# Second group's results loaded as 2 KB a token into the old h area, output stores moved to another queue, and the stores of the first group reordered among the loads

## The chip, the cores and the metric

One NeuronCore of one Trainium2 chip runs the whole program. The metric is the time of one execution on the device, in microseconds (us); lower is better. TensorE is called PE, VectorE DVE, ScalarE ACT, GpSimd POOL and SyncE SP; SPq and POOLq are the instruction streams from which SP and POOL issue transfers.

## The reference, cut to what matters

3125 nodes of 256 numbers go through a three-layer graph network, added to a mixing block, and then through a mixture of experts: each token chooses the two best of eight experts, and their outputs are added with weights.

```python
def _moe(tokens, router_w, w1, b1, w2, b2):
    logits = tokens @ router_w.T
    rw, re = jax.lax.top_k(jax.nn.softmax(logits, axis=-1), 2)
    rw = rw / jnp.maximum(rw.sum(-1, keepdims=True), 1e-12)
    combine = jnp.zeros((N, E)).at[jnp.arange(N)[:, None], re].set(rw)
    out = tokens
    for e in range(E):
        h = gelu(tokens @ w1[e] + b1[e], approximate=False)
        y = h @ w2[e] + b2[e]
        out = out + combine[:, e:e + 1] * y
    return out

xn = _layernorm(x)
x = x + gnn(xn, edges) + mix(xn)
x = x + _moe(_layernorm(x))        # _moe returns its tokens too
```

## The kernel before, in words

The graph layers and the mixing block take the first 900 us and are not touched. The change lies in the experts' stage, from about 905 us on.

**Tiles, groups, units.** The 3125 tokens are 25 tiles of 125. Tiles 0 to 11 are the first group, 12 to 24 the second. Once a group's experts are chosen, POOL scatters every token's row twice into a DRAM tensor sorted by expert (`scatter`, L2149). The sorted rows are cut into units of 128 rows that all use one expert: 31 units (0 to 30) for the first group, 33 (31 to 63) for the second.

**A unit's way.** SP loads unit q into one of six slots of `xs` (`load_unit`, L610). PE's turn q does three things in this order: it transposes unit q (`unit_T`, L1016), does the first product of unit q-1 (`unit_1`, L1026) and the second product of unit q-2 (`unit_2`, L1037). DVE copies the expert's weights (L1592) and adds the bias to the second product, writing y(q) to one of 24 slots of `ys` (`unit_y`, L1606). `ys` lies in the area HsA, which held h of the graph layers before.

**First group's results.** SP stores y(q) to `ys_dram` (`store_unit`, L614). When all 31 stores have landed, POOL gathers for every tile of the first group the two results of its tokens (`gather`, L2164, two transfers a tile) into one of four slots of `yg`. DVE adds them with their weights (`combine`, L1627 and L1628); `combine_beside` does tile i of the first group after y(38), y(40), y(42), y(44), y(46), y(48), y(51), y(53) and so on. The gather of tile t waits until tile t-4 is combined.

**Second group's results.** From unit 31 on POOL itself scatters y(q) to `y_dram` at the place of its token and choice (`unit_out`, L2169). In POOL's stream these alternate with the gathers: two gathers, one `unit_out`, twelve times, then the other 21. When all have landed, SP loads each tile's results straight (`load_results`, L626, 120 rows and then 5 rows, because 125 rows in one transfer are split badly over the DMA engines), again into the four slots of `yg`, so that the load of the fifth tile waits for the combine of the first. Loads and output stores (`store_out`, L630, 125 rows in one transfer) share SP's stream.

**Order of SP's stream.** It is written out by hand: load q, then store q-4. Load 31 is the first of the second group and waits until the scatters of that group have landed. Store 30 therefore follows load 34.

Of the kernel before, what the change touches and what calls it, by code (L numbers as in the profile page):

```python
# [34 lines left out]
def units_of(tiles):  # L35

    return (2 * tiles * P_TOK + N_EXP * 127) // 128


def graph_block_kernel(nc, x, src, dst, gW1, gb1, gW2, gb2, geps, ggamma, gbeta,  # L40
                       w_qkv, b_qkv, norm_g, norm_b, w_fc1, b_fc1, w_fc2, b_fc2,
                       router_w, e_w1, e_b1, e_w2, e_b2_rows, out, h_dram, acc_dram, xs_drams, ys_dram, y_dram):
    fp32 = mybir.dt.float32
# [4 lines left out]
    ALU = mybir.AluOpType  # L48
# [3 lines left out]
    N, D = x.shape  # L52
# [4 lines left out]
    P = 125  # L57
    NT = N // P
# [18 lines left out]
    GROUPS = [(sum(TOKEN_GROUPS[:g]), n) for g, n in enumerate(TOKEN_GROUPS)]  # L77
    UNITS = [units_of(n) for n in TOKEN_GROUPS]
    group_of = [g for g, n in enumerate(TOKEN_GROUPS) for _ in range(n)]
    unit_base = [sum(UNITS[:g]) for g in range(len(GROUPS))]  # L80
    unit_group = [g for g, n in enumerate(UNITS) for _ in range(n)]
    NUNIT = sum(UNITS)
    UW = 4 * D + KD
    XS, YS, YG, YB = 6, 24, 4, 11

    ctx = ExitStack()
    with ctx:
        ctx.enter_context(nc.allow_non_contiguous_dma(reason="biases as columns, a few hundred elements"))

        def sb(name, shape, dt=fp32):  # L90
            return ctx.enter_context(nc.sbuf_tensor(name, shape, dt))

        def sem(name):
            return ctx.enter_context(nc.semaphore(name))

        def sems(name, n=2):
            return [ctx.enter_context(nc.semaphore(f"{name}{i}")) for i in range(n)]
# [8 lines left out]
        HsA_area = sb("HsA", [128, NT, 2, D], fp16)  # L106
# [7 lines left out]
        def carve(area, at=0, end=None):  # L114
            where = [at]
            end = area.shape[1] if end is None else end

            def take(parts, *shape, dt=fp32):
                n = 1
                for d in shape:  # L120
                    n *= d
                words = n if dt in (fp32, i32) else (n + 1) // 2
                v = area[0:parts, where[0]:where[0] + words]
                where[0] += words
                assert where[0] <= end, (where, end)
                if dt != fp32:
                    v = v.bitcast(dt)[:, 0:n]
                if len(shape) == 2:
                    v = v.rearrange("p (a b) -> p a b", a=shape[0])
                if len(shape) == 3:  # L130
                    v = v.rearrange("p (a b c) -> p a b c", a=shape[0], b=shape[1])
                return v
            return take
# [23 lines left out]
        hrow = rows_area[0:P, :].rearrange("p (t d) -> p t d", t=NT)  # L157
# [4 lines left out]
        def table(j, n, i):  # L162
# [7 lines left out]
        x_all = tokens[0:P, :].rearrange("p (t d) -> p t d", t=NT)  # L170
# [37 lines left out]
        wts = take(P, 2, NT)  # L208
# [5 lines left out]
        ys = take(128, YS, D)  # L214
        to = take(128, YS, dt=i32)

        spare = carve(tTt.rearrange("p a k n -> p (a k n)"))(128, UNITS[1])


# [30 lines left out]
        base = take(P, 2, D)  # L250
# [56 lines left out]
        yg = take(P, YG, 2, D)  # L307
# [46 lines left out]
        u_ld, u_st = sems("u_ld", XS), sems("u_st", -(-UNITS[0] // YB) + -(-UNITS[1] // YB))  # L354
        u_T, u_xT, u_w, u_m1, u_g, u_m2, u_y = (sem("u_T"), sem("u_xT"), sem("u_w"), sem("u_m1"), sem("u_g"), sem("u_m2"),
                                                sem("u_y"))
        y_ld, y_back, y_acc, x_out = sems("y_ld", YG), sems("y_back", YG), sem("y_acc"), sem("x_out")
        q_go, q_mlp, q_moe = sem("q_go"), sem("q_mlp"), sem("q_moe")
        q_w, q_z, q_tab, q_iota, q_idx, q_oh, q_mm, q_add = (sem("q_w"), sem("q_z"), sem("q_tab"), sem("q_iota"), sem("q_idx"),
                                                             sem("q_oh"), sem("q_mm"), sem("q_add"))  # L360
# [57 lines left out]
        def tile_cols(t, n=1):  # L418
            return slice(t * P, (t + n) * P)
# [26 lines left out]
        def st_block(q):  # L446

            g = unit_group[q]
            nth = (q - unit_base[g]) // YB
            return u_st[nth + (-(-UNITS[0] // YB) if g else 0)], 16 * min(YB, UNITS[g] - nth * YB)  # L450

        def group_end(t):
            g = group_of[t]
            return g if t == GROUPS[g][0] + GROUPS[g][1] - 1 else None

        def own(eng, s):

            count, at = [0], {}

            def mark(i, k=None):  # L460
                count[0] += 1
                at[k] = count[0]
                i.then_inc(s, 1)
                if k is None:
                    eng.wait_ge(s, count[0])

            def after(k):
                eng.wait_ge(s, at[k])
            return mark, after
# [10 lines left out]
        WIDE = 120  # L480
# [10 lines left out]
        def _(sp):  # L491
# [52 lines left out]
            for j in range(NT):  # L544
                at = sp.value_load(start_i[0:1, j:j + 1], min_val=0, max_val=E - WIN)
# [66 lines left out]
            def store_unit(q):  # L612
                sp.wait_ge(u_y, q + 1)
                sp.dma_start(ys_dram[q * 128:(q + 1) * 128, :], ys[:, q % YS, :]).then_inc(st_block(q)[0], 16)  # L614

            y_rows = y_dram[0:2 * P * GROUPS[1][1], :].rearrange("(k n) d -> n k d", k=2)

            def load_results(t):

                at = (t - GROUPS[1][0]) * P  # L620
                if t == GROUPS[1][0]:
                    for q in range(unit_base[1], NUNIT, YB):
                        sp.wait_ge(*st_block(q))
                sp.wait_ge(y_acc, t - YG + 1)
                for r in (slice(0, WIDE), slice(WIDE, P)):
                    sp.dma_start(yg[r, t % YG, :, :], y_rows[at + r.start:at + r.stop, :, :]).then_inc(y_back[t % YG], 16)  # L626

            def store_out(t):
                sp.wait_ge(y_acc, t + 1)
                sp.dma_start(out[tile_cols(t), :], x_all[:, t, :]).then_inc(x_out, 16)  # L630

            for q in range(NUNIT):
                load_unit(q)
                if 0 <= q - 4 < UNITS[0]:
                    store_unit(q - 4)
            for t in range(GROUPS[0][1]):
                store_out(t)
            for t in range(GROUPS[1][0], NT):
                load_results(t)
                if t - GROUPS[1][0] >= YG - 1:  # L640
                    store_out(t - YG + 1)
            for t in range(NT - YG + 1, NT):
                store_out(t)
            sp.wait_ge(g_bad, 1)
            slow = sp.value_load(bad[0:1, 0:1], min_val=0, max_val=1)
            sp.wait_ge(x_out, 16 * NT)


            with sp.If(slow):
# [516 lines left out]
        def _(dve):  # L1166
            v = nc.vector
            mark, after = own(dve, v_own)
            step = mark
# [58 lines left out]
            for a in range(KD):  # L1228
                for hh in range(2):
                    r = slice(hh * HD, (hh + 1) * HD)  # L1230
# [387 lines left out]
            def combine(t):  # L1618
                if t == GROUPS[group_of[t]][0]:
                    weights(group_of[t])  # L1620
                if t < GROUPS[1][0]:
                    dve.wait_ge(y_ld[t % YG], 32 * (t // YG + 1))
                else:
                    dve.wait_ge(y_back[t % YG], 32 * ((t - GROUPS[1][0]) // YG + 1))
                dve.wait_ge(t_acc, t + 1)
                acc = x_all[:, t, :]
                step(v.scalar_tensor_tensor(acc, yg[:, t % YG, 0, :], wts[:, 0, t:t + 1], acc, ALU.mult, ALU.add))  # L1627
                v.scalar_tensor_tensor(acc, yg[:, t % YG, 1, :], wts[:, 1, t:t + 1], acc, ALU.mult, ALU.add).then_inc(y_acc, 1)  # L1628

            def combine_beside(q):  # L1630

# [86 lines left out]
            for t in range(GROUPS[1][0], NT):  # L1718
                combine(t)
# [77 lines left out]
        def _(act):  # L1797
            a = nc.scalar
            mark, after = own(act, a_own)
# [15 lines left out]
            for b in range(KD):  # L1815
                for hh in range(2):
                    r = slice(hh * HD, (hh + 1) * HD)
# [128 lines left out]
            for turn in range(TURNS):  # L1946
# [30 lines left out]
                for q in units_due(turn):  # L1977
# [4 lines left out]
                    if 0 <= q - 14 < NT:  # L1982
                        tok_acc(q - 14)

            act.wait_ge(g_bad, 1)
            slow = act.value_load(bad[0:1, 0:1], min_val=0, max_val=1)
            with act.If(slow):
# [23 lines left out]
        def _(pool):  # L2011
            g = nc.gpsimd
            mark, after = own(pool, p_own)
# [5 lines left out]
                            pattern=[[-1, 128]], channel_multiplier=1).then_inc(s_const, 1)  # L2019
# [16 lines left out]
            for t in range(NT):  # L2036
# [10 lines left out]
                            pattern=[[1, 128]], channel_multiplier=-1).then_inc(w_pool, 1)  # L2047
# [39 lines left out]
            step = mark  # L2087
# [35 lines left out]
            def token_constants():  # L2123
                pool.wait_ge(g_bad, 1)

                first, n = GROUPS[1]
                g.iota(hrow[:, first:first + n, D:D + 1], pattern=[[P, n], [0, 1]], base=0, channel_multiplier=1,
                       allow_small_or_imprecise_dtypes=True)
                g.memset(euler[:, :], math.e)
                g.iota(iota_q[:, :], pattern=[[1, QM]], base=0, channel_multiplier=0, allow_small_or_imprecise_dtypes=True)  # L2130
                g.memset(trie[:, :], 1.0).then_inc(s_clear, 1)
                pool.wait_ge(s_clear, 3)
                g.affine_select(out=trie[:, :], in_=trie[:, :], compare_op=ALU.is_gt, fill=0.0, base=0,
                                pattern=[[1, 128]], channel_multiplier=-1).then_inc(r_pool, 1)
                pool.wait_ge(r_pool, 1)
# [15 lines left out]

            def second_rows(first, n):
                ids = tok[:, first:first + n, D:D + 1]
                mark(g.tensor_scalar(ids, ids, float(P * GROUPS[1][1]), None, ALU.add))


            def gather(t):
# [49 lines left out]
            first, n = GROUPS[1]  # L2207
# [87 lines left out]
```

## Time and profile before

| | |
|---|---|
| median of three runs | 1145.73 us (1145.24 to 1151.39) |
| the profiled execution's own time | 1142.72 us |
| its span, first to last instruction | 1141.0 us |
| PE busy | 1005.1 us (88%) |
| DVE, POOL, ACT busy | 681.3, 455.4, 375.3 us |
| DMA engines, mean over the span | 58 GB/s |

Times of rows count from the start of the span. The span is 1.7 us shorter than the execution's own time, and that execution was 3.0 us faster than the median of the three other runs.

### The profile page before, as it was taken

How to read it: one execution, taken by the hardware profiler on the slowest of the kernel's cores; microseconds unless marked ns; L12 is line 12 of the kernel's file. 1: busy time of each engine (PE TensorE's matmuls, PEld its weight loads, DVE VectorE, ACT ScalarE, POOL GpSimd, SP SyncE). 2: the span in 40 equal slices, each digit the busy share in tenths (PEclk: the TensorE clock that was granted, in tenths of full speed). 3: DMA queues.
4: the chain of work that ended last, by engine and by line, in shares of the span. 5: the costliest groups of instructions: out<-in, count | busy, mean ns of one | idle time of the engine just before them, and what ended most of it. 6: DMA issues, size and time to landing. Idle time of an engine off the chain costs nothing.

```text
span 1141.0 us, 20689 instructions
## 1 busy us (share of the span) xinstructions
PE 1005.1 (88%) x7153; PEld 764.0 (67%) x7153; DVE 681.3 (60%) x1664; ACT 375.3 (33%) x1102; POOL 455.4 (40%) x635
## 2 busy tenths in 40 slices
PE   7999999789999999997898999999988988898840
PEld 5688987567888888854465467556655667787730
DVE  7565356778999999422476234237754575456634
ACT  3332322344555555512132022102211132564410
POOL 7275554200243443324243123123337524728770
PEclk9899999899999999999999899999998998999985
DMA  8300120004330000000500000310003203654455
GB/s 208 133 12 1 12 58 17 23 2 172 104 47 1 2 2 1 2 1 1 143 1 1 1 1 1 122 60 1 1 3 97 72 10 90 177 146 139 131 163 176
DMA packets 77070, 66.62 MB, mean 58 GB/s; under 512 B 28665, under 2 KB 73093, under 8 KB 76882
## 3 DMA queue, kind: packets, MB, share of 16 engines
q1 hardware_dynamic: 65906, 51.34, 15.8%
q0 software_dynamic: 11056, 13.90, 4.6%
q8 instruction: 61, 1.00, 0.4%
q14 instruction: 47, 0.39, 0.1%
HBM read 40.72 MB, written 32.81 MB: 64 GB/s over the span
## 4 chain that ended last, share of the span: by engine, by line
PE 57%; DVE 14%; POOL 10%; issue 7%; ACT 5%; DMA 4%; SPq 2%; DVEq 0%; POOLq 0%; ACTq 0%
PE bank L919 18%; PE bank L811 5%; PE bank L824 5%; PE bank L1026 4%; PE bank L952 4%; PE bank L1037 4%; PE bank L895 4%; PE bank L938 3%; POOL xs_rows L2149 2%; DMA arena<-xs_rows 2%; DVE arena L1402 2%; PE bank L788 2%; POOL work L2108 2%; DMA arena<-y_rows 2%; POOL small L2025 1%
## 5 line engine op out<-in xcount | busy, mean ns | idle before, releaser
L895 PE MATMUL bank<-arena,HsA 125*128 125x250 fp8e4 (+1 forms) x1200 | 160.5, 274 | 0.0
L919 PE MATMUL bank<-arena,tokens 125*128 125x500 fp8e4 (+2 forms) x700 | 143.8, 357 | 0.0
L919 PE MATMUL bank<-arena,HsA 125*128 125x500 fp8e4 (+2 forms) x700 | 143.0, 356 | 0.0
L2024 POOL TENSOR_SCALAR small<-small 125x1 f32<-125x1 f32 x75 | 26.8, 358 | 260.3 <-DVE small L1445 189.8
L1878 ACT ACTIVATE arena<-bank 125x500 fp8e4<-125x500 f32 (+1 forms) x175 | 95.2, 551 | 82.7 <-PE bank L876 81.4
L895 PEld LDWEIGHTS bank<-arena,HsA 125*128 125x128 f16 x1200 | 109.8, 97 | 15.2
L919 PEld LDWEIGHTS bank<-arena,tokens 125*128 125x128 f16 x700 | 68.2, 98 | 62.2 <-issue 4.2
L1402 DVE TENSOR_TENSOR arena<-arena 128x1024 f16<-128x1024 f16 x150 | 107.8, 735 | 2.0 <-PE bank L876 1.6
L919 PEld LDWEIGHTS bank<-arena,HsA 125*128 125x128 f16 x700 | 68.5, 100 | 59.5 <-issue 2.3
L1439 DVE TENSOR_TENSOR work<-bank,rows_area 125x256 f32<-125x256 f32 x75 | 31.7, 423 | 113.2 <-PE bank L952 112.3
L2099 POOL TENSOR_TENSOR small<-small 125x1 f32<-125x1 f32 x50 | 29.0, 580 | 151.2 <-DVE small L1448 151.0
L952 PE MATMUL bank<-work 128*125 128x256 f32 x300 | 79.8, 388 | 10.8 <-ACT work L1889 10.7
L1900 ACT ACTIVATE rows_area<-work 125x256 f32<-125x256 f32 x75 | 31.3, 417 | 172.5 <-DVE work L1455 131.1
L1889 ACT ACTIVATE work<-bank,small 128x125 f32<-128x125 f32 x150 | 46.2, 360 | 114.7 <-PE bank L938 114.6
L1026 PE MATMUL bank<-arena 128*128 128x128 f32 x512 | 71.3, 283 | 13.8 <-ACT arena L1935 6.8
L876 PE MATMUL bank<-arena 128*128 128x125 f16 x625 | 64.2, 220 | 19.0 <-DVE arena L1402 14.9
L938 PE MATMUL bank<-zT,work 128*128 128x125 f32 x600 | 79.5, 276 | 0.0
L938 PEld LDWEIGHTS bank<-zT,work 128*128 128x128 f32 x600 | 76.3, 192 | 4.3
L2149 POOL DMA_INDIRECT xs_rows<-rows_area,work x50 | 65.6, 1313 | 31.4 <-issue 27.1
L1026 PEld LDWEIGHTS bank<-arena 128*128 128x128 f32 x512 | 63.6, 195 | 19.2 <-ACT arena L1935 9.9
L824 PE MATMUL bank<-arena 128*125 128x256 f32 x300 | 75.1, 398 | 1.3 <-DVE tokens L1298 1.3
L811 PE MATMUL bank<-arena 128*128 128x125 f32 x600 | 71.9, 276 | 0.0
(266 smaller groups left out, 1847.6 us busy)
## 6 DMA issues: line engine op xcount, KB each, us to landing
xs_rows<-in_x SPq DMA_DIRECT2D x2, 3125.0 KB
arena<-xs_rows SPq DMA_DIRECT2D x33, 128.5 KB, 2.7
arena<-in_L_ffn_w SPq DMA_DIRECT2D x16, 256.0 KB, 3.9
arena<-xs_rows SPq DMA_DIRECT2D x31, 128.0 KB, 3.6
ys_rows<-HsA SPq DMA_DIRECT2D x31, 128.0 KB
h_rows<-rows_area SPq DMA_DIRECT2D x5, 625.0 KB
acc_rows<-tokens SPq DMA_DIRECT2D x5, 625.0 KB
tokens<-acc_rows SPq DMA_DIRECT2D x5, 625.0 KB
```

What stands on the lines that cost most here:

```text
L811: i = mm(o, lhsT=fc1[:, k, m * 128:(m + 1) * 128], rhs=hmT[:, t % 2, k, :], start=(k == 0), stop=(k == KD - 1))
L824: i = mm(bank[f2_bank(t)][0:P, 0:D], lhsT=gT[:, t % 2, k, :], rhs=fc2[:, k, :], start=(k == 0), stop=(k == KF - 1))
L876: i = mm(bank[2 + n % 2][:, tile_cols(ii)], lhsT=oh[:, n % 2, ii, :], rhs=oh[:, n % 2, 4 + ii, 0:P], start=True, stop=True)
L895: ins = mm(bank[4 + f][:, 0:w * P], lhsT=HsA[:, i, part, f * 128:(f + 1) * 128], rhs=table(at, w, i), start=(i == 0 and part == 0), stop=( ...
L919: ins = mm(bank[b][:, 0:w * P], lhsT=hs_of(l)[:, i, part, f * 128:(f + 1) * 128], rhs=table(at, w, i), start=(i == 0 and part == 0), stop= ...
L938: i = mm(bank[6][:, tile_cols(m)], lhsT=W1[:, k, m * 128:(m + 1) * 128], rhs=zT[:, k, tile_cols(t)], start=(k == 0), stop=(k == KD - 1))
L952: i = mm(bank[7][0:P, 0:D], lhsT=tTs[:, n % 2, k, :], rhs=W2[:, k, :], start=(k == 0), stop=(k == KD - 1))
L1026: i = mm(bank[1 + q % 2][:, m * 128:(m + 1) * 128], lhsT=wcur[:, q % 3, k * D + m * 128:k * D + (m + 1) * 128], rhs=xT[:, q % 2, k, :], st ...
L1402: v.tensor_tensor(oh[:, n % 2, :, :].rearrange("p c (n w) -> p c n w", w=2), pairs(Vd[:, j % 2, 8 * g:8 * g + 8, :], 64), in_pairs(iota1, ...
L1878: a.activation(table(j, 1, slice(4 * g, 4 * g + w)).rearrange("p j i d -> p (j i d)"), bank[2 + n % 2][0:P, 0:w * P], ACT.Copy, scale=0.12 ...
L1889: i = a.activation(tTs[:, n % 2, m, :], bank[6][:, tile_cols(m)], ACT.Relu, bias=b1c[:, m:m + 1], scale=8.0)
L2149: g.indirect_dma_start(out=xs_drams[n], out_offset=bass.IndirectOffsetOnAxis(ap=pos[:, k, t:t + 1], axis=0), in_=tok[:, t, 0:D + n], in_of ...
```

## The change

Three things are edited.

1. Each token's two results in `y_dram` now lie beside each other (row 2n+k in place of k*1625+n), so that a load reads 2 KB a token. The loads of the first twelve tiles of the second group go to HsA, where `ys` lay, and the thirteenth to slot 0 of `yg`; none of them waits for a combine any more. SP issues all 26 in a row. The 13 tiles have four semaphores (3, 3, 3 and 4 tiles), and a combine waits until all the tiles of its semaphore have landed.
2. The output stores of the second group move from SP's to ACT's stream, each as 120 and 5 rows.
3. SP's order of loads and stores around unit 31: load 30, stores 26, 27, 28, load 31, store 29, load 32, store 30, load 33 and so on. Up to load 29 it is as before.

```diff
-            y_rows = y_dram[0:2 * P * GROUPS[1][1], :].rearrange("(k n) d -> n k d", k=2)
+            y_rows = y_dram[0:2 * P * GROUPS[1][1], :].rearrange("(n k) d -> n (k d)", k=2)

             def load_results(t):
                 at = (t - GROUPS[1][0]) * P
-                if t == GROUPS[1][0]:
-                    for q in range(unit_base[1], NUNIT, YB):
-                        sp.wait_ge(*st_block(q))
-                sp.wait_ge(y_acc, t - YG + 1)
                 for r in (slice(0, WIDE), slice(WIDE, P)):
-                    sp.dma_start(yg[r, t % YG, :, :], y_rows[at + r.start:at + r.stop, :, :]).then_inc(y_back[t % YG], 16)
+                    sp.dma_start(both_results(t)[r, :, :].rearrange("p k d -> p (k d)"),
+                                 y_rows[at + r.start:at + r.stop, :]).then_inc(y_back[back_of[t]], 16)

+            def stores_behind(q):
+                if q == unit_base[1] - 1:
+                    return range(q - 4, unit_base[1] - 2)
+                if q >= unit_base[1] - 1:
+                    return [q - 2] if q - 2 < UNITS[0] else []
+                return [q - 4] if q >= 4 else []
+
             for q in range(NUNIT):
                 load_unit(q)
-                if 0 <= q - 4 < UNITS[0]:
-                    store_unit(q - 4)
+                for a in stores_behind(q):
+                    store_unit(a)
             for t in range(GROUPS[0][1]):
-                store_out(t)
+                sp.wait_ge(y_acc, t + 1)
+                sp.dma_start(out[tile_cols(t), :], x_all[:, t, :]).then_inc(x_out, 16)
+            for g in range(2):
+                for q in range(unit_base[g], unit_base[g] + UNITS[g], YB):
+                    sp.wait_ge(*st_block(q))
             for t in range(GROUPS[1][0], NT):
                 load_results(t)
-                if t - GROUPS[1][0] >= YG - 1:
-                    store_out(t - YG + 1)
-            for t in range(NT - YG + 1, NT):
-                store_out(t)
...
+            def both_results(t):
+                at = t - GROUPS[1][0]
+                return yb[:, at, :, :] if at < YS // 2 else yg[:, at - YS // 2, :, :]
+            BACK = [GROUPS[1][0] + GROUPS[1][1] * k // 4 for k in range(5)]
+            back_of = {t: k for k in range(4) for t in range(BACK[k], BACK[k + 1])}
...
+            for t in range(GROUPS[1][0], NT):                  # ScalarE's stream
+                act.wait_ge(y_acc, t + 1)
+                for r in (slice(0, WIDE), slice(WIDE, P)):
+                    act.dma_start(out[t * P + r.start:t * P + r.stop, :], x_all[r, t, :]).then_inc(x_out, 16)
...
-                g.iota(hrow[:, first:first + n, D:D + 1], pattern=[[P, n], [0, 1]], base=0, channel_multiplier=1,
+                g.iota(hrow[:, first:first + n, D:D + 1], pattern=[[2 * P, n], [0, 1]], base=0, channel_multiplier=2,
...
-                mark(g.tensor_scalar(ids, ids, float(P * GROUPS[1][1]), None, ALU.add))
+                mark(g.tensor_scalar(ids, ids, 1.0, None, ALU.add))
```

## Rows read from the trace of the kernel before

**Rows 1.** The page's chain that ended last: shares of the span by engine.
```profile
PE 57%; DVE 14%; POOL 10%; issue 7%; ACT 5%; DMA 4%; SPq 2%; DVEq 0%; POOLq 0%; ACTq 0%
```

**Rows 2.** POOL's waits from 950 us on: total us, times, longest.
```profile
POOL arena L2164 <- DMA ys_rows<-HsA: 15.3, 1, 15.3
...
POOL arena L2164 <- DVE tokens L1628: 1.6, 1, 1.6
```

**Rows 3.** Timeline of POOL, 995 to 1112 us: start, duration, instruction, idle before.
```profile
1006.63 1.25 POOL L2149 DMA_INDIRECT xs_rows<-rows_area,work  x1 [0.30 <-issue]
1023.16 1.53 POOL L2164 DMA_INDIRECT arena<-ys_rows,work  x1 [15.28 <-DMA ys_rows<-HsA]
...
1041.63 1.22 POOL L2164 DMA_INDIRECT arena<-ys_rows,work  x1 [0.31 <-issue]
...
1072.55 1.63 POOL L2164 DMA_INDIRECT arena<-ys_rows,work  x1 [1.58 <-DVE tokens L1628]
...
1108.89 0.96 POOL L2169 DMA_INDIRECT y_rows<-HsA  x1 [0.30 <-issue]
```

**Rows 4.** Timeline of SP's stream, 1012 to 1021 us: loads are L610, stores L614.
```profile
1012.50 0.32 SPq L610 DMA_DIRECT2D arena<-xs_rows  x1
1014.59 0.32 SPq L614 DMA_DIRECT2D ys_rows<-HsA  x1
...
1016.93 1.44 SPq L610 DMA_DIRECT2D arena<-xs_rows  x1
...
1020.53 0.32 SPq L614 DMA_DIRECT2D ys_rows<-HsA  x1
```

**Rows 5.** Timeline of PE's transposes (L1016) and DVE's bias add (L1606), same stretch.
```profile
1015.70 0.38 PE L1016 MATMUL bank<-ident,arena 128*128 128x128 f32 x2
...
1016.11 0.42 DVE L1606 TENSOR_TENSOR HsA<-bank,arena 128x256 f32<-128x256 f32 x1 [0.40 <-PE bank L1037]
...
1017.68 0.38 PE L1016 MATMUL bank<-ident,arena 128*128 128x128 f32 x2
...
1020.08 0.42 DVE L1606 TENSOR_TENSOR HsA<-bank,arena 128x256 f32<-128x256 f32 x1 [0.41 <-PE bank L1037]
...
1020.13 0.44 PE L1016 MATMUL bank<-ident,arena 128*128 128x128 f32 x2 [0.30 <-DMA arena<-xs_rows]
```

**Rows 6.** All 64 unit loads (L610): from issue to landing.
```profile
DMA to landing us min/median/max: 2.0/3.1/4.7
```

**Rows 7.** Windows: length, busy (x) of PE, PEld, DVE, ACT, POOL, PEclk, DMA share, GB/s.
```profile
949.00:951.00 2.00, 0.21 (x1) 0.00 (x0) 1.78 (x7) 0.01 (x1) 0.00 (x0) 1.00 0.31 95
...
953.00:957.00 4.00, 4.00 (x25) 3.91 (x25) 2.29 (x12) 0.75 (x3) 0.97 (x1) 0.50 0.21 66
```

**Rows 8.** Timeline of PE: a first product before and after a gap.
```profile
947.29 1.06 PE L1026 MATMUL bank<-arena 128*128 128x128 f32 x8
...
954.68 1.91 PE L1026 MATMUL bank<-arena 128*128 128x128 f32 x8
```

**Rows 9.** Timeline of DVE: end of the combine of tile 0.
```profile
1039.64 0.48 DVE L1628 SCALAR_TENSOR_TENSOR tokens<-arena,zT,tokens 125x256 f32<-125x256 f32 x1
```

**Rows 10.** Timeline of SP's stream at the end: the first loads of results.
```profile
1111.41 2.95 SPq L626 DMA_DIRECT2D arena<-y_rows  x8
```

**Rows 11.** Timeline of DVE at the end: combines of tiles 12, 23 and 24.
```profile
1114.60 0.48 DVE L1627 SCALAR_TENSOR_TENSOR tokens<-arena,zT,tokens 125x256 f32<-125x256 f32 x1 [13.00 <-DMA arena<-y_rows]
1115.12 0.48 DVE L1628 SCALAR_TENSOR_TENSOR tokens<-arena,zT,tokens 125x256 f32<-125x256 f32 x1
...
1133.80 0.48 DVE L1627 SCALAR_TENSOR_TENSOR tokens<-arena,zT,tokens 125x256 f32<-125x256 f32 x1 [0.84 <-DMA arena<-y_rows]
...
1135.61 0.49 DVE L1627 SCALAR_TENSOR_TENSOR tokens<-arena,zT,tokens 125x256 f32<-125x256 f32 x1 [0.81 <-DMA arena<-y_rows]
```

**Rows 12.** Windows at the end, columns as above.
```profile
1113.00:1115.00 2.00, 0.00 (x0) 0.00 (x0) 0.41 (x1) 0.00 (x0) 0.00 (x0) 0.50 0.99 280
1121.00:1129.00 8.00, 0.00 (x0) 0.00 (x0) 3.85 (x9) 0.00 (x0) 0.00 (x0) 0.50 0.60 201
1133.00:1137.00 4.00, 0.00 (x0) 0.00 (x0) 1.94 (x4) 0.00 (x0) 0.00 (x0) 0.50 0.34 120
```

More of the change, by code:

```diff
@@ L215, in graph_block_kernel @@
         to = take(128, YS, dt=i32)
+        yb = HsA_area.rearrange("p t a d -> p (t a d)").bitcast(fp32)[0:P, 0:YS * D].rearrange("p (t k d) -> p t k d", k=2, d=D)
         spare = carve(tTt.rearrange("p a k n -> p (a k n)"))(128, UNITS[1])
@@ L356, in graph_block_kernel @@
                                                 sem("u_y"))
-        y_ld, y_back, y_acc, x_out = sems("y_ld", YG), sems("y_back", YG), sem("y_acc"), sem("x_out")
+        y_ld, y_back, y_acc, x_out = sems("y_ld", YG), sems("y_back", 4), sem("y_acc"), sem("x_out")
         q_go, q_mlp, q_moe = sem("q_go"), sem("q_mlp"), sem("q_moe")
@@ L625, in load_results @@
                 for r in (slice(0, WIDE), slice(WIDE, P)):
-                    sp.dma_start(yg[r, t % YG, :, :], y_rows[at + r.start:at + r.stop, :, :]).then_inc(y_back[t % YG], 16)
-            def store_out(t):
+                    sp.dma_start(both_results(t)[r, :, :].rearrange("p k d -> p (k d)"),
[6 more added lines that the diff above has]
+                return [q - 4] if q >= 4 else []
@@ L629, in store_out @@
+            for q in range(NUNIT):
+                load_unit(q)
+                for a in stores_behind(q):
+                    store_unit(a)
+            for t in range(GROUPS[0][1]):
                 sp.wait_ge(y_acc, t + 1)
                 sp.dma_start(out[tile_cols(t), :], x_all[:, t, :]).then_inc(x_out, 16)
-            for q in range(NUNIT):
-                load_unit(q)
-                if 0 <= q - 4 < UNITS[0]:
-                    store_unit(q - 4)
-            for t in range(GROUPS[0][1]):
-                store_out(t)
+            for g in range(2):
+                for q in range(unit_base[g], unit_base[g] + UNITS[g], YB):
+                    sp.wait_ge(*st_block(q))
@@ L638, in _ @@
             for t in range(GROUPS[1][0], NT):
                 load_results(t)
-                if t - GROUPS[1][0] >= YG - 1:
-                    store_out(t - YG + 1)
-            for t in range(NT - YG + 1, NT):
-                store_out(t)
             sp.wait_ge(g_bad, 1)
             slow = sp.value_load(bad[0:1, 0:1], min_val=0, max_val=1)
-            sp.wait_ge(x_out, 16 * NT)
+            sp.wait_ge(x_out, 16 * (GROUPS[0][1] + 2 * GROUPS[1][1]))
             with sp.If(slow):
@@ L1623, in combine @@
                 else:
-                    dve.wait_ge(y_back[t % YG], 32 * ((t - GROUPS[1][0]) // YG + 1))
+                    dve.wait_ge(y_back[back_of[t]], 32 * (BACK[back_of[t] + 1] - BACK[back_of[t]]))
                 dve.wait_ge(t_acc, t + 1)
                 acc = x_all[:, t, :]
-                step(v.scalar_tensor_tensor(acc, yg[:, t % YG, 0, :], wts[:, 0, t:t + 1], acc, ALU.mult, ALU.add))
-                v.scalar_tensor_tensor(acc, yg[:, t % YG, 1, :], wts[:, 1, t:t + 1], acc, ALU.mult, ALU.add).then_inc(y_acc, 1)
+                y2 = yg[:, t % YG, :, :] if t < GROUPS[1][0] else both_results(t)
+                step(v.scalar_tensor_tensor(acc, y2[:, 0, :], wts[:, 0, t:t + 1], acc, ALU.mult, ALU.add))
+                v.scalar_tensor_tensor(acc, y2[:, 1, :], wts[:, 1, t:t + 1], acc, ALU.mult, ALU.add).then_inc(y_acc, 1)
             def combine_beside(q):
```

## The prediction, made blind

> **What bounds the kernel now.** I read the page first. Its chain of waits is mostly PE [rows 1], as an average over the whole span; the edits lie in the last 130 us, so only that stretch counts. There I read POOL's waits, then POOL's timeline backwards from the end. The reader is to see a relay in it.
>
> - POOL issues its last scatter for the second group at 1006.63 and then stands still until 1023.16, 15.3 us, because the first group's stores have not landed [rows 2, 3].
> - From 1023.16 to 1109.85 (1108.89 + 0.96) POOL issues 24 gathers and 33 scatters of results almost without a gap. Its only later wait of note is 1.58 us before 1072.55, for a combine of DVE [rows 2, 3]: PE and DVE run close beside it, but from 1072.55 on issuing alone sets the time.
> - At 1111.41 the last scatter has landed and SP starts to load results [rows 10]. The tail from there to the span's end, 1141.0, is 29.6 us.
>
> So the end is: landing of store 30, plus 88.3 us in which POOL is the limit, plus the tail. One edit touches the start of this relay and two the tail.
>
> **Edit 3, SP's order: what it costs.** The last of the 31 stores, at 1020.53, is store 30 and follows load 34; counted back, load 31 is at 1012.50, store 27 at 1014.59, load 33 at 1016.93 [rows 4]. PE's transpose of unit 31 is at 1015.70, of 32 at 1017.68, of 33 at 1020.13; y(28) is ready at 1016.53 (1016.11 + 0.42) and y(30) at 1020.50 [rows 5].
>
> First, what is gained by letting stores go ahead of load 31's wait. Nothing: load 31 leaves at 1012.50, and store 27 behind it leaves 2.1 us later, when its own y is ready. Store 30 leaves 0.03 us after y(30) [rows 4, 5]. No store was held up.
>
> Now what is lost. In the new order load 31 stands behind store 28, which waits for y(28). But y(28) comes out of PE's turn 30, and turn 31 begins with the transpose of unit 31. The load can only be issued when PE already wants it. The same holds for load 32 behind store 29 and load 33 behind store 30. Load 34 and the rest follow at once, so it is three bubbles. Queued behind the waiting stores on SP are just these loads; who waits for them is PE, and through y(29) and y(30) again SP.
>
> Load 31 would leave at 1016.93, the place where load 33 leaves now. From that issue to the transpose is 3.20 us (1016.93 to 1020.13 [rows 4, 5]); all loads have 2.0, 3.1 and 4.7 as least, median and most [rows 6]. I take 3.2.
>
> - Transpose 31: 1020.1 in place of 1015.70, +4.4.
> - From transpose 32 to y(30) ready is 2.82 (1017.68 to 1020.50). With 0.4 between a store's release and the next load's issue (a store's issue takes 0.32 [rows 4]), one bubble turn lasts 2.82 + 0.4 + 3.2 = 6.4.
> - Transpose 32: 1026.5, +8.9. y(30) and store 30: +8.9.
> - Transpose 33: 1032.9, +12.8.
>
> With a landing of 2.0 these are +3.2, +6.5 and +9.2; with 4.7 they are +5.9, +11.9 and +17.3.
>
> PE's clock adds to it. [...] Each bubble here idles PE for about 4 us. [...] I take half, 0.9 a turn: 1.8 before store 30, 2.7 for PE as a whole. So POOL's gathers may start 10.7 late, and PE is 15.5 late (bounds 9.2 and 22.4, from the fastest landing at full clock and the slowest at half).
>
> Which lateness reaches the end? The gather of tile 4 starts at 1041.63 and needs the combine that ended at 1040.12 [rows 3, 9]: 1.5 us of slack. PE's, and so DVE's, lateness exceeds POOL's by 4.8, more than that slack. The gather at 1072.55 had no slack at all. After it everything is POOL's own issuing. I let the whole 15.5 through; nothing in PE's later turns waits on something that would now be early.
>
> **Edits 1 and 2, the tail: what they give back.** A tile's load now waits for a free slot of four, and the combines come every 1.81 us (1133.80 to 1135.61) though the two DVE instructions need 1.04, because DVE waits for data [rows 11]. With the loads nearly over, in 1133:1137, the DMA share is 0.34 at 120 GB/s [rows 12]: a third of the 16 engines, which is what five engines would show, and 125 = 5 x 25. While only 120-row loads are under way, in 1113:1115, the share is 0.99. So one store of 125 rows puts 25 KB on each of five engines, and the loads 18 KB on the same (8 rows of 2 KB, and one of the 5-row piece): 43 KB in 1.81 us, 42 ns a KB. The tail is bound by five busy engines, and the new stores of 120 and 5 rows bring that to 18 + 9 = 27 KB.
>
> The new tail starts at the same point of the relay. The first combine came 3.2 us after the first issue [rows 10, 11], of which 0.8 is data and 2.4 fixed. The last four tiles share a semaphore, so their first combine waits for all 13 loads; by then the busiest engines have moved 13 x 18 + 8 x 9 = 306 KB. At 42 ns a KB that is 12.9 us; at 57, which is 280 GB/s over 16 engines [rows 12], 17.4. Then come four combines (4.2) and what lies from the last combine to the span's end, 4.35 now (1136.65 to 1141.0), 4.65 with a second piece to issue. New tail: 2.4 + 12.9 + 4.2 + 4.65 = 24.2, or 28.7. It gives back 5.4 or 0.9. If DMA were no limit, DVE would be: first three tiles landed after 4.7, 13 combines in 13.5, end 4.65: 22.9, a gain of 6.7. I take 4.0, nearer the quick end because the engines ran at 42 ns for most of the tail. SP's 26 issues at 0.37 each (2.95 for 8 [rows 10]) are 9.6 us and hidden behind the data. The iota and the +1 cost what they cost now. Waiting for three tiles before the first combine costs some 1.5 us at the front and is in the sum.
>
> [...]
>
> **Sum.** +15.5 - 4.0 = +11.5 us against the profiled execution's 1142.72: 1154.2. That execution lies 3.0 under the median of the three runs, 1145.73; on the median it is 1157.2, and I give 1157.
>
> **Rivals.**
> 1. *Forecast, late loads outweigh the tail.* +11.5, own range +6 to +20. Chance 0.66.
> 2. *Lateness mostly absorbed.* The loads land in 2.0, the clock stays up, and only store 30's lateness, 6.5, reaches the end; the tail gives 4 to 6.7. Result 0 to +2.5, about 1147, within 0.5%. For it: the short landings exist [rows 6]. Against it: the gathers' wait for combines, with 1.5 us of slack and then none. With the cases between, chance 0.20.
> 3. *Faster: POOL makes the lateness up.* Its issues vary: a gather takes 1.22 at its quickest and 1.5 to 1.6 elsewhere, a scatter 0.96 [rows 3]. If all ran at the quick price with 0.30 between, 24 x 1.52 + 33 x 1.26 = 78.1 us in place of 86.7, 8.6 regained. It would take a POOL that is never held by DVE. With the least lateness, 6.5, and the tail's 4.0 the result is -6.1, about 1140. It decides once POOL regains more than the lateness less the tail's gain and 5.7, here 8.2; with the forecast's lateness nothing reaches that. Against it: PE will be later than POOL, so POOL waits more, not less. Chance 0.08.
> 4. *The tail gets no better*: all engines at 57 ns or slower, loads and stores in each other's way: +15 and above, about 1161. Chance 0.06, within slower.
>
> A change of under 0.5%, 5.7 us, can't be told from none here. Faster 0.08 (rival 3), same 0.20 (rival 2), slower 0.72. The range leaves out rival 3, the low edge of rival 2 and the far slow end: 1145 to 1166.
>
> **What would show it.** Right: loads 31, 32, 33 (L610) each just behind a store and about 6 us apart, PE idle for some 4 us before each of their transposes with DMA named as releaser, a granted clock of 0.50 in part of 1017 to 1037, POOL's long wait grown from 15.3 to about 26, a new or longer wait of a gather for a combine, and a tail of about 25 us with combines nearer 1.04 apart. Wrong: transposes 31 to 33 two microseconds apart as now; POOL's wait unchanged; or a tail under 20 us.

## The result and the profile after

The changed kernel takes 1154.31 us, the median of ten runs (1147.88 to 1161.54), against 1146.02 us for ten runs of the kernel before. The ratio is 1.0076 with a 95% interval of 1.0057 to 1.0094: slower by 0.8%, 8.3 us between the medians.

The two profiled executions differ by more, 1159.36 against 1142.72, because one lies above its median and the other below. Much of the gap opens ahead of what was changed: the first unit load is issued at 912.30 in the profile after and at 906.53 before, with the same work ahead of it, and by store 26, at the end of the part of SP's stream that both kernels share, the gap is 7.5 us (1019.50 against 1012.00). So I don't compare the spans, but stretches between two events on the experts' stage.

The chain of waits of the page looks almost as before, as [rows 1], and says nothing of the change:

```profile
PE 56%; DVE 13%; POOL 10%; issue 7%; ACT 5%; DMA 4%; SPq 3%; DVEq 0%; POOLq 0%; ACTq 0%
```

POOL's waits from 950 us on, in the kernel after, answer to [rows 2]:

```profile
POOL arena L2181 <- DMA ys_rows<-HsA: 30.8, 1, 30.8
...
POOL arena L2181 <- DVE tokens L1639: 4.7, 3, 2.2
```

The long wait for the first group's stores has doubled, and the gathers now wait three times for a combine. POOL's first scatter of a second group's result waits as well, for DVE to write y(31):

```profile
1046.17 1.03 POOL L2186 DMA_INDIRECT y_rows<-HsA  x1 [2.49 <-DVE HsA L1616]
```

Not all of the longer wait, 15.5 us more, is the new order: 10.9 of it lie between transpose 30 and store 30, and 4.6 ahead of transpose 30, where SP's stream is as before. In e1 below, which has the same order, the wait is 25.0. SP's stream shows where the 10.9 come from, as [rows 4]; loads are L620, stores L624:

```profile
1019.50 4.28 SPq L624 DMA_DIRECT2D ys_rows<-HsA  x3
1023.95 0.32 SPq L620 DMA_DIRECT2D arena<-xs_rows  x1
1030.91 0.32 SPq L624 DMA_DIRECT2D ys_rows<-HsA  x1
1031.27 0.43 SPq L620 DMA_DIRECT2D arena<-xs_rows  x1
1038.29 0.32 SPq L624 DMA_DIRECT2D ys_rows<-HsA  x1
1038.65 20.54 SPq L620 DMA_DIRECT2D arena<-xs_rows  x11
```

Loads 31, 32 and 33 each follow a store directly and are 7.3 us apart. PE's timeline, transposes (L1026) 30 to 34 and one first product (L1036), as [rows 5, 8]:

```profile
1020.61 0.38 PE L1026 MATMUL bank<-ident,arena 128*128 128x128 f32 x2
...
1026.10 0.69 PE L1026 MATMUL bank<-ident,arena 128*128 128x128 f32 x2 [3.35 <-DMA arena<-xs_rows]
1026.58 1.92 PE L1036 MATMUL bank<-arena 128*128 128x128 f32 x8
...
1033.48 0.69 PE L1026 MATMUL bank<-ident,arena 128*128 128x128 f32 x2 [3.28 <-DMA arena<-xs_rows]
...
1040.92 0.69 PE L1026 MATMUL bank<-ident,arena 128*128 128x128 f32 x2 [3.34 <-DMA arena<-xs_rows]
...
1044.82 0.63 PE L1026 MATMUL bank<-ident,arena 128*128 128x128 f32 x2
```

Three bubbles, each of 3.3 us before the transpose, and the work between them at half pace: 1.92 for eight matmuls, not 1.06. The windows of that stretch and of the tail, as [rows 7, 12]:

```profile
1026.00:1044.00 18.00, 11.29 (x41) 9.31 (x42) 2.24 (x4) 4.02 (x12) 2.45 (x2) 0.50 0.18 54
...
1136.00:1138.00 2.00, 0.00 (x0) 0.00 (x0) 0.00 (x0) 0.00 (x0) 0.00 (x0) 0.50 0.94 287
1138.00:1144.00 6.00, 0.00 (x0) 0.00 (x0) 3.67 (x9) 0.00 (x0) 0.00 (x0) 0.50 0.95 252
1144.00:1152.00 8.00, 0.00 (x0) 0.00 (x0) 6.23 (x15) 0.00 (x0) 0.00 (x0) 0.50 0.82 281
```

The granted clock is 0.50 over all 18 us. In the tail the DMA engines are now busy at 252 to 287 GB/s where they were at 201 [rows 12]. The tail's timeline, as [rows 10, 11]: loads, first combine, first combine of the last four, last combine.

```profile
1134.38 9.23 SPq L631 DMA_DIRECT2D HsA<-y_rows  x24
1139.36 0.48 DVE L1638 SCALAR_TENSOR_TENSOR tokens<-HsA,zT,tokens 125x256 f32<-125x256 f32 x1 [13.39 <-DMA HsA<-y_rows]
...
1150.22 0.48 DVE L1638 SCALAR_TENSOR_TENSOR tokens<-HsA,zT,tokens 125x256 f32<-125x256 f32 x1 [1.19 <-DMA arena<-y_rows]
...
1153.49 0.48 DVE L1639 SCALAR_TENSOR_TENSOR tokens<-arena,zT,tokens 125x256 f32<-125x256 f32 x1
```

From the first load to the end of the span (1157.6) it is 23.2 us, against 29.6.

### The profile page after: what moved, and what is told of

It reads as the page before. It is cut to its first block, busy times and chain, and to the rows that moved or that the text cites. A ratio compares the mean times of both kernels' runs of the same rounds, so it can differ in the third digit from the quotient of the medians.

```text
span 1157.6 us, 20703 instructions
## 1 busy us (share of the span) xinstructions
PE 1013.2 (88%) x7153; PEld 772.3 (67%) x7153; DVE 679.2 (59%) x1664; ACT 374.7 (32%) x1102; POOL 452.7 (39%) x635
## 3 DMA queue, kind: packets, MB, share of 16 engines
q1 hardware_dynamic: 62591, 49.67, 15.3%
q10 hardware_dynamic: 1885, 1.67, 0.5%
## 4 chain that ended last, share of the span: by engine, by line
PE 56%; DVE 13%; POOL 10%; issue 7%; ACT 5%; DMA 4%; SPq 3%; DVEq 0%; POOLq 0%; ACTq 0%
PE bank L929 18%; PE bank L821 6%; PE bank L834 5%; PE bank L962 4%; PE bank L1036 4%; PE bank L905 4%; PE bank L1047 3%; PE bank L948 3%; DMA arena<-xs_rows 3%; POOL xs_rows L2166 2%; DVE arena L1412 2%; PE bank L798 2%; POOL work L2125 2%; POOL small L2042 1%; DVE work L1449 1%
## 5 line engine op out<-in xcount | busy, mean ns | idle before, releaser
L1889 ACT ACTIVATE arena<-bank 125x500 fp8e4<-125x500 f32 (+1 forms) x175 | 95.1, 551 | 82.8 <-PE bank L886 81.4
L1036 PE MATMUL bank<-arena 128*128 128x128 f32 x512 | 73.4, 289 | 18.7 <-issue 9.5
L1036 PEld LDWEIGHTS bank<-arena 128*128 128x128 f32 x512 | 66.2, 202 | 23.6 <-issue 12.3
L2166 POOL DMA_INDIRECT xs_rows<-rows_area,work x50 | 63.8, 1275 | 29.6 <-issue 26.5
```

The source lines that it names most:

```text
L1036: i = mm(bank[1 + q % 2][:, m * 128:(m + 1) * 128], lhsT=wcur[:, q % 3, k * D + m * 128:k * D + (m + 1) * 128], rhs=xT[:, q % 2, k, :], st ...
L1889: a.activation(table(j, 1, slice(4 * g, 4 * g + w)).rearrange("p j i d -> p (j i d)"), bank[2 + n % 2][0:P, 0:w * P], ACT.Copy, scale=0.12 ...
L2166: g.indirect_dma_start(out=xs_drams[n], out_offset=bass.IndirectOffsetOnAxis(ap=pos[:, k, t:t + 1], axis=0), in_=tok[:, t, 0:D + n], in_of ...
```

## The experiments

Every kernel is read by the same four stretches, each a difference of two starts (or of a start and the span's end) in its profile: transpose 30 to store 30; first gather to the first gather of tile 10; from there to the first load of results; and the tail. From store 30 to the first gather it is 2.6 us in all. A ratio compares the timed executions of a kernel with those of the kernel before that ran beside them (medians 1147.63 us for e1 to e4, 1146.72 for f1 to f4, 1147.77 for g1 to g4), and times in us by the ratio are that share of the median. It can differ by one or two us from the difference of the two medians; where it matters both are given.

| kernel | transpose 30 to store 30 | gather 0 to tile 10 | to first result load | tail | ratio to before (95%) |
|---|---|---|---|---|---|
| before | 6.8 | 49.4 | 38.9 | 29.6 | |
| after | 17.7 | 54.0 | 39.4 | 23.2 | 1.0076 (1.0057 to 1.0094) |
| e1 order only | 15.4 | 53.5 | 38.9 | 30.1 | 1.0124 (1.0098 to 1.0150) |
| e2 one bubble | 12.0 | 49.1 | 38.2 | 30.2 | 1.0043 (1.0021 to 1.0064) |
| e3 tail only | 7.6 | 49.3 | 38.6 | 23.6 | 0.9941 (0.9918 to 0.9963) |
| e4 order, PE kept busy | 14.0 | 51.9 | 38.7 | 29.9 | 1.0080 (1.0055 to 1.0104) |

**e1: SP's new order alone, in the kernel before.**

```diff
             for q in range(NUNIT):
                 load_unit(q)
-                if 0 <= q - 4 < UNITS[0]:
-                    store_unit(q - 4)
+                for a in stores_behind(q):        # as in the change
+                    store_unit(a)
```

> Only SP's new order of loads and stores around unit 31, in the kernel before. Theory (the late loads cost PE three bubbles, the tail gave some of it back): all of the lateness and none of the gain, +15.5 as in the prediction's sum, 1161 to 1163, transposes 31 to 33 about 7 us apart. Rival (the order costs little and the slower result comes from something in the new loads or stores): within 3 us of before.

Measured: 1160.11 against 1147.63, ratio 1.0124, +14.2 us by the ratio (interval 11.2 to 17.2), +12.5 between the medians. The order is the whole loss and more. The profiled execution is the quickest of the six, 1154.03, with a mean granted clock of 0.959 where the other five have 0.953 to 0.955; its stretches add up to 12.7 more than before. Its transposes 31 to 33:

```profile
1017.24 0.44 PE L1022 MATMUL bank<-ident,arena 128*128 128x128 f32 x2 [3.31 <-DMA arena<-xs_rows]
...
1022.69 0.69 PE L1022 MATMUL bank<-ident,arena 128*128 128x128 f32 x2 [3.25 <-DMA arena<-xs_rows]
...
1029.79 0.69 PE L1022 MATMUL bank<-ident,arena 128*128 128x128 f32 x2 [3.27 <-DMA arena<-xs_rows]
```

The first turn between bubbles takes 5.45 and the second 7.10: here the granted clock was still 1.00 in the turn behind the first bubble (1017.3 to 1019.4) and 0.55 on average in the turn behind the second (1022.7 to 1026.5). The rival of cheap order falls.

**e2: one late load in place of three.** Load 31 stays behind store 28; stores 29 and 30 follow loads 33 and 34. The edit is against e1.

```diff
                 if q == unit_base[1] - 1:
                     return range(q - 4, unit_base[1] - 2)
-                if q >= unit_base[1] - 1:
-                    return [q - 2] if q - 2 < UNITS[0] else []
-                return [q - 4] if q >= 4 else []
+                if q > unit_base[1] + 1:
+                    return [q - 4] if q - 4 < UNITS[0] and q - 4 >= unit_base[1] - 2 else []
+                return [q - 4] if q >= 4 and q < unit_base[1] - 1 else []
```

> As e1, but only load 31 is placed behind store 28; load 32 follows it at once and stores 29 and 30 come behind loads 33 and 34 as before. Theory: one bubble in place of three. In the profile after, the first bubble made transpose 31 late by 3.5 and its turn ran at a granted clock of 0.50, 1.7 longer: PE late by 5 to 6, the end by +5. If POOL's start were what counts and PE's lateness were absorbed: +4. Rival (bubbles cost nothing): within 1 of before.

Measured: 1151.93 against 1147.63, ratio 1.0043, +4.9 us (4.3 between the medians). A single bubble, with a granted clock of 0.56 on average in its turn (1023.12 to 1026.66; 1.91 for the second product, not 1.03), makes store 30 5.2 later than in the kernel before (12.0 for 6.8). POOL's waits have no row for a combine or for a y: after one bubble PE is 4.6 late and POOL 5.2, so the stretch to tile 10 stays 49.1. With three bubbles it grows to 53.5.

**e3: the changed kernel with SP's old order.**

```diff
             def stores_behind(q):
-                ...
+                return [q - 4] if 0 <= q - 4 < UNITS[0] else []
```

> The changed kernel with SP's old order (store q-4 behind load q). Theory: the tail of 23.2 us stays, the lateness goes: 6.4 faster than before, 1139 to 1140. Rival (the tail was only shorter because something upstream had been late): within 1.5 of before.

Measured: 1140.87 against 1147.63, ratio 0.9941, -6.8 us (interval 4.2 to 9.4 faster). Run again beside later kernels (g1): 1141.31, ratio 0.9952 (0.9931 to 0.9973). The two halves of the change add up within the noise: +14.2 - 6.8 = +7.4 by the ratios, and +8.7 was measured; by the medians +12.5 - 6.8 = +5.7, and +8.3.

**e4: e1 with PE kept busy in the bubbles.** 14 extra products of the identity ahead of each of the transposes 31, 32 and 33, into a bank that nobody reads. If the clock is a part of the price, e4 is faster than e1.

```diff
             def unit_T(q):
+                if unit_base[1] <= q < unit_base[1] + 3:
+                    for k in range(14):
+                        nc.tensor.matmul(bank[6][:, 0:128], lhsT=ident[:, :], rhs=ident[:, :], start=True, stop=True)
                 pe.wait_ge(u_ld[q % XS], 16 * (q // XS + 1))
```

> As e1, with 14 extra small products of the identity on PE, into a bank that nobody reads, ahead of each of the transposes 31, 32 and 33 while it waits for the load. They are extra work and change no output. [...] Rival (the clock is no part of the price, or the lateness at the end is set by the loads alone): same as e1 or slower.

Measured: 1156.04, ratio 1.0080, +9.2 us: 5.0 less than e1 by the ratios and 4.1 by the medians, with more work in it. Each of the two ratios is good to about 2.9 us, so the size of this gain is rough; the turns in the profile show the clock's part more sharply. The window of its bubbles and transposes 31 to 33:

```profile
1023.00:1041.00 18.00, 17.29 (x137) 16.25 (x136) 4.21 (x8) 5.63 (x16) 2.16 (x2) 1.00 0.26 76
```

```profile
1027.39 0.44 PE L1025 MATMUL bank<-ident,arena 128*128 128x128 f32 x2 [0.27 <-DMA arena<-xs_rows]
...
1032.98 0.44 PE L1025 MATMUL bank<-ident,arena 128*128 128x128 f32 x2 [0.27 <-DMA arena<-xs_rows]
...
1038.49 0.44 PE L1025 MATMUL bank<-ident,arena 128*128 128x128 f32 x2 [0.18 <-DMA arena<-xs_rows]
```

At a clock of 1.00 a turn takes 5.6 and 5.5. So the late load costs 5.5 - 2.0 = 3.5 a turn, and the clock 1.6 to 1.9 more where it has fallen.

The four kernels with bubbles also show how much of PE's lateness comes through to the end. PE's is read from transpose 30 to transpose 34, 8.4 us before; the end's is the sum of the first three columns of the table, 95.1 before.

| kernel | PE later by | first result load later by |
|---|---|---|
| e2 one bubble | 4.6 | 4.2 |
| e4 order, PE kept busy | 10.2 | 9.5 |
| e1 order only | 13.1 | 12.7 |
| after | 15.8 | 16.1 |

In each profile nearly all of it comes through.

**The tail taken apart.** Four kernels, each one edit away from before (f1) or from e3 (f2 to f4).

```diff
 # f1, kernel before: store_out of the second group
-                sp.dma_start(out[tile_cols(t), :], x_all[:, t, :]).then_inc(x_out, 16)
+                for r in (slice(0, WIDE), slice(WIDE, P)):
+                    sp.dma_start(out[t * P + r.start:t * P + r.stop, :], x_all[r, t, :]).then_inc(x_out, 16)
...
 # f2, from e3: ScalarE's stores whole again
-                for r in (slice(0, WIDE), slice(WIDE, P)):
-                    act.dma_start(out[t * P + r.start:t * P + r.stop, :], x_all[r, t, :]).then_inc(x_out, 16)
+                act.dma_start(out[t * P:(t + 1) * P, :], x_all[:, t, :]).then_inc(x_out, 16)
...
 # f3, from e3: the split stores behind all loads in SP's stream, none on ScalarE's
 # f4, from e3: y_rows = "(k n) d -> n k d" and ids t*P + p, + P*13 for the second choice, as before
```

> The kernel before with one edit: the output stores of the second group go as 120 and 5 rows, still from SP's stream, loads and slots as before. Theory (five engines that carry whole 125-row stores bound the tail): 27 KB in place of 43 a tile on the busiest engines, a combine every 1.2 or so in place of 1.81, since the round trip through four slots is then the limit; 3 to 6 us faster than before, most of what the whole tail edit gives (6.8 in e3). Rival (the four slots and the waits for them were the limit, which only loads all at once remove): within 1.5 of before.

> e3 with one edit undone: the stores of the second group are of 125 rows again, on ScalarE's queue. Theory of the five engines: 13 x 43 KB at 42 ns a KB is 23.5 us of transfers, a tail of about 28, so 1 to 2 faster than before and 5 slower than e3. Rival (loads all at once are what pays): as e3 within 1.5.

> e3 with one edit undone: the stores (120 and 5 rows) follow all 26 loads in SP's stream. The first store can leave only when all loads are issued, some 9.5 us after the first, against 6.0 in the profile after. Theory: the transfers are the limit and the order among them matters little: as e3 within 1.5. Rival (ScalarE's queue is what pays): 3 or more slower than e3.

> e3 with one edit undone: each token's two results lie apart again, and a load reads two pieces of 1 KB a token. Theory: bytes on the busiest engines count, not pieces: as e3 within 1.5. Rival (pieces of 2 KB move better when all engines are busy): 2 or more slower than e3.

| kernel | tail | median, us | ratio to before (95%) |
|---|---|---|---|
| f1 split stores alone | 27.4 | 1144.09 | 0.9977 (0.9955 to 0.9998) |
| f2 loads at once, whole stores | 29.0 | 1145.53 | 0.9994 (0.9971 to 1.0018) |
| f3 e3, stores on SP | 23.0 | 1140.30 | 0.9947 (0.9925 to 0.9969) |
| f4 e3, 1 KB pieces | 24.6 | 1145.96 | 0.9983 (0.9962 to 1.0004) |
| g1 e3 again | 24.5 | 1141.31 | 0.9952 (0.9931 to 0.9973) |
| g2 f4 again | 24.7 | 1142.37 | 0.9956 (0.9937 to 0.9975) |

The expectations stand above in the order of the table's first four rows. f1: the split alone is worth 2.6 (interval 0.2 to 5.2), less than the 3 to 6 expected. Its last two tiles, first instruction of each combine:

```profile
1140.63 0.48 DVE L1631 SCALAR_TENSOR_TENSOR tokens<-arena,zT,tokens 125x256 f32<-125x256 f32 x1 [0.56 <-DMA arena<-y_rows]
...
1142.09 0.48 DVE L1631 SCALAR_TENSOR_TENSOR tokens<-arena,zT,tokens 125x256 f32<-125x256 f32 x1 [0.46 <-DMA arena<-y_rows]
```

A combine every 1.46 here, 1.67 on average from tile 17 on, better than 1.81 but still waiting for data. What holds the loads up is not the slots alone. From 1129 to 1140 SP issues almost without a pause, with 0.3 us of waits in all; a tile's two stores and two loads take it 1.5 to 1.6:

```profile
1130.58 0.72 SPq L626 DMA_DIRECT2D arena<-y_rows  x2
1131.34 0.69 SPq L634 DMA_DIRECT2D out_x<-tokens  x2
1132.08 0.79 SPq L626 DMA_DIRECT2D arena<-y_rows  x2
```

So in f1 the split stores stand in the way of the loads in one stream, with 0.69 of a tile's 1.5 to 1.6, a cost that the moved stores of the full change don't have. The split with the stores on ScalarE's stream and the loads still in four slots was not run; f1 may so show less than the split is worth by itself. f2: with all loads at once but whole stores, the combines end as early as in e3, 20.2 after the first load (e3: 19.9), but the span ends 8.8 after the last combine, in e3 3.6. The stores are queued up, and behind the last combine the DMA share is 0.29; five of 16 engines busy all the time would be 5 / 16, 0.31.

```profile
1131.96 0.48 DVE L1635 SCALAR_TENSOR_TENSOR tokens<-arena,zT,tokens 125x256 f32<-125x256 f32 x1
...
1132.00:1141.00 9.00, 0.00 (x0) 0.00 (x0) 0.44 (x1) 0.00 (x0) 0.00 (x0) 0.50 0.29 101
```

(1131.96 + 0.48 against a span of 1141.2.) So neither edit gives much without the other, and together they give more than the sum: in the tails 2.2 and 0.6 for 5.1 to 6.0, in the ratios 2.6 and 0.7 (which can't be told from none) for 5.5 to 6.8. f3: once all loads are issued first, the queue from which the stores are issued makes no difference that shows, 23.0 of tail against 23.6 and 24.5, and medians of 1140.30 against 1140.87 and 1141.31. f4 and g2 are the same kernel: +5.1 and +1.1 against e3 and g1 by medians. Their tails are about 1 longer, and the first figure did not come again; what pieces of 2 KB are worth by themselves is below what these runs resolve.

**g3, g4: the other direction.** If a load's lead over PE is what counts, more lead than before must help.

```diff
             def stores_behind(q):
-                return [q - 4] if 0 <= q - 4 < UNITS[0] else []
+                return [q - 6] if 0 <= q - 6 < UNITS[0] else []
...
 # g4 also: 7 semaphores for the loads of results
-        BACK = [GROUPS[1][0] + GROUPS[1][1] * k // 4 for k in range(5)]
+        BACK = [12, 13, 15, 17, 19, 21, 23, 25]
```

> e3 once more, beside the next three on the same chip. As e3: 6 to 7 faster than before.

> f4 once more: its measured times lay 5 above e3's though its tail, 24.6, is only 1.1 longer. If the tail is all that the pieces of 1 KB change: 1 slower than g1. If they cost something that the profile of f4 did not hold: 4 to 5 slower than g1.

> g1 with the loads further ahead of the stores in SP's stream: store q-6 behind load q in place of q-4, the opposite of what the change did at unit 31. A load then waits for its slot only and stands ahead of the y that it used to follow. Theory (what counts in SP's order is how far a load is ahead of PE): PE's waits for unit loads before store 30, 4.6 in 7 in the profile before, shrink to 1 or less, and the result is 3 to 5 faster than g1, 1136. Rival (the stores must not be held behind loads, as the new order has it): store 25 and later wait for the second group's scatters, gathers start later, slower than g1.

> g3, and the 13 loads of results on seven semaphores (1, 2, 2, 2, 2, 2 and 2 tiles) in place of four (3, 3, 3, 4). The first combine starts 1.5 earlier and the last two tiles, not four, wait for the last load. If the transfers' end sets the tail's: two combines fewer behind it, 2 less; 1 to 2 faster than g3, near 1134. If not: as g3.

g3: 1136.91, ratio 0.9918 (0.9893 to 0.9943), 4.4 under g1 by the medians and 3.9 by the ratios, whose intervals just overlap. PE's waits from 938 to 1023 us in g1 begin with

```profile
PE bank L1022 <- DMA arena<-xs_rows: 6.1, 7, 2.2
```

and g3's list has no such row. Its SP stream (loads L620, stores L624) shows the very hold-up that the new order avoids:

```profile
1004.73 0.32 SPq L624 DMA_DIRECT2D ys_rows<-HsA  x1
1009.02 0.32 SPq L620 DMA_DIRECT2D arena<-xs_rows  x1
1009.38 0.43 SPq L624 DMA_DIRECT2D ys_rows<-HsA  x1
...
1017.08 0.32 SPq L624 DMA_DIRECT2D ys_rows<-HsA  x1
```

Load 31 waited until 1009.02 for the scatters, and store 25 behind it with it, though DVE had written y(25) at 1006.78:

```profile
1006.36 0.42 DVE L1612 TENSOR_TENSOR HsA<-bank,arena 128x256 f32<-128x256 f32 x1
```

Store 25 was held 2.6 us, store 26 1.2, store 27 0.2, and the later ones not at all. The last store, at 1017.08, is the one that POOL waits for, and it left 0.02 us after its y. From first store to store 30 it is 77.4 us in g3 and 78.2 in g4; in the eight profiles with the old order (before, e3, f1 to f4, g1, g2) it is 80.6 to 83.6. The gain of the longer lead is clear of that spread. g4: 1135.56, ratio 0.9902 (0.9871 to 0.9934), a tail of 21.8 against 23.5 in g3. The 1.35 between g4's and g3's medians is inside the noise; the tails differ by 1.7, near the 2 expected. g4 is about 1% faster than the kernel before and the fastest that was run.

## Why the prediction was right

The way and the mechanism came out, and the size lies inside the range: +11.5 forecast (1157), +8.3 to 8.7 measured (1154.31), nearest to the first rival. That the two terms came out as they did is in part luck: two errors in the price of a turn nearly cancelled, and both the lateness and the tail's gain were mis-sized, by 1 to 3 us each, both of which made the forecast too slow. Step by step:

- *No store was held up.* Right. g3 goes further: even where stores are really held, for up to 2.6 us, no loss shows, since store 30 is the one that counts.
- *Three bubbles, since a load behind store q-3 leaves when PE already wants it.* Right: transposes 5.5, 7.4 and 7.4 us after one another, DMA named as the releaser.
- *A bubble turn of 6.4 at full clock.* Too long: 5.5 (e4). The step from issue to transpose was taken as 3.2 from the row of load 33; in the bubbles it was 2.15 to 2.3 (1023.95 to 1026.10), near the least of [rows 6]. The row of load 33 was a poor one to take: its issue alone lasts 1.44 us in [rows 4], where the other transfers of that stretch take 0.32 to 0.45, and those of its unit loads whose landing the profile has, issued at 1012.50, 1014.95 and 1018.91, landed 2.0, 2.2 and 2.4 us later. So the short landings were there to be read in the stretch that the edit touches.
- *Half of the clock's price, 0.9 a turn.* The 0.9 is the author's estimate, half of what two products lose if each takes 1.91 in place of 1.06 [rows 8]; no run shows a turn with that half. Too little for the profile after: 1.9 in all three turns, at a granted 0.50. In e1's it was nothing, 1.6 and 1.5, so 3.1 in all for the 2.7 of the sum. In the profile after these two errors nearly cancelled, by luck: 7.3 expected a turn, 7.4 found. That the clock is a part of the price was only assumed in the prediction; e4 shows it, with turns of 5.5 and 5.6 at a granted 1.00 and a transpose 34 only 2.0 behind 33, and 4 to 5 us regained by products that do nothing.
- *Store 30 late by 10.7.* 10.9 (17.7 for 6.8) in the profile after, 8.6 in e1.
- *PE's greater lateness passes to the end through the gathers' wait for combines.* Right, but it is not the only way: 4.6 more on the way to tile 10, of which the combines' waits give 3.1 (4.7 for 1.6) and the wait of POOL's first scatter for y(31) 2.2 (2.49, where 0.30 is usual); POOL's issues win 0.7 back. The prediction has only the first. In all it is 10.9 + 4.6 + 0.6 = 16.1 against 15.5 for this execution; over e1's six runs it is 14.2 by the ratio and 12.5 by the medians, less than the 15.5. After a single bubble (e2) this second part does not arise, as its 49.1 shows.
- *The tail gives back 4.0.* Mis-sized: 6.4 in the profile, 6.8 and 5.5 in time (e3, g1). The last four combines began 15.8 after the first load (15.3 at the quick end of the sum), so the quick end was the right one; the four combines took 3.8, not 4.2; and from the last combine to the span's end it was 3.7, not 4.65. That last step goes with the split, not with the extra piece to issue: it is 3.6 to 3.7 in all nine profiles with split stores, f1 among them, and 4.4 to 5.2 in the four with whole stores behind loads in four slots.
- *The tail is bound by five busy engines, and the new stores relieve them.* Half right. Five is the author's estimate from a DMA share of 0.34 [rows 12], as are the 18, 25 and 9 KB on each of them. f2's 0.29, 4.6 of 16 engines, is near it, but no view here names single engines: how a transfer's rows are spread over them was not shown. The split alone pays 2.6; the sum treated the five engines as the only limit. In f1 the next limit is close behind: loads that wait for a slot in one stream with the stores, where SP issues almost without a pause at 1.5 to 1.6 a tile. Taking away the waits for slots alone (f2) pays 0.7, which can't be told from none. That limits lie close together is why only both edits show; which part of the second limit is the slots and which is SP's issuing, no run here separates.

## What to carry to other kernels

In a queue written out by hand, a load placed behind a store inherits the store's wait (loads 32 and 33 were issued 0.36 us after stores 29 and 30, and PE stood idle 3.3 us for each): before moving a store ahead, ask which turn makes its data and which turn wants the load, and count both the late load (3.5 us a turn here) and the lower granted clock of the turn behind the bubble (1.6 to 1.9 us a turn where it had fallen). A stretch gained (the tail, -6.8) and a stretch lost (the order, +14.2) came in one change here; measured apart, the one is a gain to keep and the other, turned round, a further gain of about 4. Where two limits lie close (here whole stores, with a DMA share of 0.34 or less at the end, and loads that wait for slots behind stores in one stream), each edit alone looks nearly worthless: 2.6 and 0.7 us here, for 5.5 to 6.8 together.

## What the runs showed that was not expected

- How long a unit load takes to land differs by stretch, whether PE waits for it or not. In the kernel before it is 2.0 to 2.4 us for those issued from 1010 to 1020, with PE busy for 9.44 of the 10 us, and 2.9 to 4.7 (median 3.8) for those from 957 to 1008, while POOL scatters the second group's tokens (issued from 957.7 to 1006.6); the median of 3.1 [rows 6] mixes them. A latency is to be read from the stretch that the edit touches.
- With three bubbles of 3.3 us between 4 us of work the granted clock was 0.50 for 18 us in one execution, while in e1 it was 1.00 in the turn after the first bubble, 5.45 us long. The same order can so differ by 1.9 us in a turn between executions.
- With the same instructions ahead of it, the first unit load came between 906.1 (e1) and 914.3 (f4) in the profiles. This spread is as large as the effects studied, and is why stretches were compared. Within a kernel the longer executions tend to be those with the lower mean granted clock: f1's twelve go from 1139.28 us at 0.963 to 1149.18 at 0.954.
